# Gathered batched matmul: x[0]'s second pair issued behind the first gather, and the casts of batch 0 reordered

### Which function is being tuned?

```python
def reference(x, itok, T):            # x: (32, 512, 512) f32, itok: (32,) int32, T: (100, 512, 512) f32
    Tb = T[itok - 1]
    return x + jnp.einsum('bij,bjk->bik', Tb, x)
```

### What does the change do?

The second pair of x[0] is issued only once the first gather has begun (its instruction on GpSimd has ended). ScalarE casts the first pair of x[0] chunk by chunk, and casts chunk 1 of T ahead of the second pair of x[0]. VectorE cuts the low parts in the same new order. The counts that the waits use follow from that.

```diff
--- before.py
+++ after.py
@@ -28,10 +28,10 @@
 
 
 
-X_FIRST = (1, 1, 4, 4)
-T_FIRST = (3, 5, 6, 7)
-T0_HALF = 2
-FIRST = 7
+X_FIRST = (1, 2, 6, 6)
+T_FIRST = (4, 5, 7, 8)
+T0_HALF = 3
+FIRST = 8
 EACH = PAIRS * (1 + PAIR)
 
 
@@ -125,10 +125,10 @@
 
 
             sp.wait_ge(zeros_ready, 1)
-            for h in range(PAIRS):
-                sp.dma_start(x_in[0][:, h * PAIR:(h + 1) * PAIR], x_by_pair[0][h]).then_inc(x_pair_loaded[0][h], 16)
-
-
+            sp.dma_start(x_in[0][:, :PAIR], x_by_pair[0][0]).then_inc(x_pair_loaded[0][0], 16)
+
+
+            sp.dma_start(x_in[0][:, PAIR:], x_by_pair[0][1])._wait_ge(gathers_begun, T0_CHUNK0).then_inc(x_pair_loaded[0][1], 16)
             sp.dma_start(x_in[1][:, :PAIR], x_by_pair[1][0])._wait_ge(gathers_begun, T1_PAIR0).then_inc(x_pair_loaded[1][0], 16)
             sp.dma_start(x_in[1][:, PAIR:], x_by_pair[1][1])._wait_ge(gathers_begun, T1_PAIR1).then_inc(x_pair_loaded[1][1], 16)
             sp.dma_start(x_in[2][:], x_by_partition[2])._wait_ge(gathers_begun, T2_WHOLE).then_inc(x_loaded[2], 16)
@@ -245,15 +245,16 @@
             act.wait_ge(zeros_ready, 1)
             nc.scalar.copy(settled[:], zeros[:, :2])
 
-            nc.scalar.copy(x_high[0][:, :PAIR], x_in[0][:, :PAIR])._wait_ge(x_pair_loaded[0][0], 16).then_inc(high_ready, 1)
+            for c in range(PAIR):
+                nc.scalar.copy(x_high[0][:, c], x_in[0][:, c])._wait_ge(x_pair_loaded[0][0], 16).then_inc(high_ready, 1)
             act.wait_ge(t_chunk_loaded[0], 16)
             for h in range(HALVES):
                 columns = slice(h * HALF, (h + 1) * HALF)
                 nc.scalar.copy(t_high[0][:, 0, columns], t_in[0][:, 0, columns]).then_inc(high_ready, 1)
+            nc.scalar.copy(t_high[0][:, 1], t_in[0][:, 1])._wait_ge(t_chunk_loaded[1], 16).then_inc(high_ready, 1)
             nc.scalar.copy(x_high[0][:, PAIR:], x_in[0][:, PAIR:])._wait_ge(x_pair_loaded[0][1], 16).then_inc(high_ready, 1)
-            for c in range(1, TILES):
-                loaded = t_chunk_loaded[1] if c == 1 else t_pair_loaded[0][1]
-                nc.scalar.copy(t_high[0][:, c], t_in[0][:, c])._wait_ge(loaded, 16).then_inc(high_ready, 1)
+            for c in range(PAIR, TILES):
+                nc.scalar.copy(t_high[0][:, c], t_in[0][:, c])._wait_ge(t_pair_loaded[0][1], 16).then_inc(high_ready, 1)
             for b in range(1, BC):
                 s = b % CUTS
                 if b >= CUTS:
@@ -303,14 +304,16 @@
             nc.vector.scalar_tensor_tensor(partition_index[:], matrix[:, 2:], 1.0, partition_row[:],
                                            ALU.mult, ALU.add).then_inc(later_index_ready, 1)
 
-            cut_low_x(0, 0, PAIR)
+            for c in range(PAIR):
+                cut_low_x(0, c, 1)
             for h in range(HALVES):
                 columns = slice(h * HALF, (h + 1) * HALF)
                 nc.vector.tensor_tensor(t_low[0][:, 0, columns], t_in[0][:, 0, columns],
                                         t_high[0][:, 0, columns].bitcast(F32),
                                         ALU.subtract)._wait_ge(high_ready, T0_HALF + h).then_inc(low_ready, 1)
+            cut_low_t(0, 1)
             cut_low_x(0, PAIR, PAIR)
-            for c in range(1, TILES):
+            for c in range(PAIR, TILES):
                 cut_low_t(0, c)
             for b in range(1, BC):
                 for c in range(0, TILES, PAIR):
```

### What did one profiled run look like?

One profiled execution on the slowest core, in us unless ns is written; L12 is line 12 of the kernel. 1 busy time (PEld: TensorE's weight loads), 2 busy tenths in 40 slices (PEclk: granted clock), 3 DMA queues, 4 the chain that ended last, 5 costly groups with the idle time before them and its releaser, 6 DMA issues.

```text
span 63.3 us, 601 instructions; the slowest of 8 cores (62.1 to 63.3 us)
## 1 busy us (share of the span) xinstructions
PE 57.4 (91%) x216; PEld 45.0 (71%) x216; DVE 30.5 (48%) x49; ACT 18.2 (29%) x27; POOL 8.6 (14%) x14
## 2 busy tenths in 40 slices
PE   0999956999999999999999999999999999999900
PEld 0444405888888888888888888888888888889800
DVE  1040066946004939970299999992049040404220
ACT  1800339361019193000996996000000000000000
POOL 3008888881000000000000000000000000000000
PEclk9999999998888888888888888888888888888888
DMA  0298896989999999999996101930000496040621
GB/s 0 40 228 292 248 168 189 217 287 308 287 297 334 339 279 331 331 341 341 362 409 269 72 0 83 419 160 0 0 0 0 176 409 243 14 162 16 212 69 35
DMA packets 3042, 12.62 MB, mean 199 GB/s; under 512 B 480, under 2 KB 736, under 8 KB 2144
## 3 DMA queue, kind: packets, MB, share of 16 engines
q1 hardware_dynamic: 2016, 8.26, 36.4%
q0 software_dynamic: 880, 4.19, 23.8%
q10 hardware_dynamic: 144, 0.13, 0.6%
HBM read 8.39 MB, written 4.19 MB: 199 GB/s over the span
## 4 chain that ended last, share of the span: by engine, by line
PE 79%; DMA 11%; issue 2%; DVE 2%; ACT 1%; ACTq 0%; POOLq 0%
PE y_sum L212 18%; PE y_sum L207 18%; PE y_sum L206 18%; DMA t_in<-table,chunk_index 7%; PE y_sum L238 7%; PE y_sum L237 7%; PE y_sum L234 7%; DMA token<-tokens 3%; PE y_sum L189 2%; PE y_sum L190 1%; PE y_sum L193 1%; DVE y_out L327 1%; ACT t_high L252 1%; DVE chunk_index L298 0%; DVE matrix L296 0%
## 5 line engine op out<-in xcount | busy, mean ns | idle before, releaser
L207 PE MATMUL y_sum<-x_low,t_high 128*128 128x512 f32 x44 | 18.9, 430 | 0.0
L206 PE MATMUL y_sum<-x_high,t_high 128*128 128x512 f32 x44 | 18.9, 429 | 0.0
L276 DVE TENSOR_TENSOR x_low<-x_in,x_high 128x1024 fp32r<-128x1024 f32 x8 | 9.8, 1221 | 13.8 <-ACT x_high L265 8.8
L286 DVE TENSOR_TENSOR y_out<-y_sum,x_in 128x512 f32<-128x512 f32 x15 | 9.5, 682 | 10.0 <-PE y_sum L238 6.4
L212 PE MATMUL y_sum<-x_high,t_low 128*128 128x512 f32 x44 | 13.4, 433 | 0.0
L212 PEld LDWEIGHTS y_sum<-x_high,t_low 128*128 128x128 f32 x44 | 9.6, 218 | 1.9
L206 PEld LDWEIGHTS y_sum<-x_high,t_high 128*128 128x128 f32 x44 | 9.5, 216 | 1.9
L207 PEld LDWEIGHTS y_sum<-x_low,t_high 128*128 128x128 f32 x44 | 9.5, 216 | 1.9
L281 DVE TENSOR_TENSOR t_low<-t_in,t_high 128x512 fp32r<-128x512 f32 x15 | 9.7, 684 | 0.9 <-ACT t_high L256 0.9
L265 ACT CAST x_high<-x_in 128x1024 fp32r<-128x1024 f32 x6 | 6.3, 1048 | 12.3 <-DMA x_in<-x 11.6
L179 PE MATMUL y_sum<-zeros 128*128 128x512 f32 x12 | 7.4, 778 | 1.5 <-DVE zeros L289 1.5
(11 more groups left out here) (28 smaller groups left out, 16.8 us busy)
## 6 DMA issues: line engine op xcount, KB each, us to landing
out<-y_out SPq DMA_DIRECT2D x3, 1024.0 KB, 4.3
x_in<-x SPq DMA_DIRECT2D x4, 512.0 KB, 7.4
x_in<-x SPq DMA_DIRECT2D x2, 1024.0 KB, 18.9
out<-y_out SPq DMA_DIRECT2D x3, 256.0 KB, 3.9
out<-y_out SPq DMA_DIRECT2D x1, 128.0 KB, 2.6
out<-y_out ACTq DMA_DIRECT2D x1, 128.0 KB, 2.4
t_in<-table,pair_index POOLq DMA_INDIRECT x3, 10.6
t_in<-table,chunk_index POOLq DMA_INDIRECT x2
```

What stands on the lines that cost most here:

```text
L206: first = nc.tensor.matmul(y_sum[s][:, m], high, x_high[s][:, c], start=(c == 0), stop=False)
L207: second = nc.tensor.matmul(y_sum[s][:, m], high, x_low[s][:, c], start=False, stop=False)
L276: nc.vector.tensor_tensor(x_low[b % CUTS][:, c:c + tiles], x_in[b][:, c:c + tiles], x_high[b % CUTS][:, c:c + tiles].bitcast(F32), ALU.sub ...
L286: nc.vector.tensor_tensor(y_out[b][:, m], y_sum[b % CUTS][:, m], x_in[b][:, m], ALU.add)._wait_ge(product_ready, b * TILES + m + 1).then_i ...
```

### What were the times without the change?

| quantity | value |
|---|---|
| time, median of 3 runs | 64.79 us (64.48 to 64.86) |
| the profiled execution | 65.13 us, of which the span of the slowest core is 63.3 us |
| spans of the eight cores | 62.1 to 63.3 us |
| granted TensorE clock, mean | 0.851 to 0.855 |
| TensorE matmul busy | 57.4 us, 91% of the span, 216 matmul records |
| VectorE, ScalarE, GpSimd busy | 30.5, 18.2 and 8.6 us |
| HBM traffic | 8.39 MB read, 4.19 MB written, 199 GB/s over the span |

### Did it help?

New time over old: 0.915, so faster.

The changed kernel took 60.53 us (median of 10 executions, 59.15 to 65.31), the kernel before beside it 64.72 us (64.25 to 66.58). The ratio is 0.915, 95% interval 0.905 to 0.925: faster. It leaves out executions in which single cores or a die ran at a lower granted clock than the rest; this matters here, since that clock turns out to make the difference.

A forecast was written before the change was run, and what follows sets the result against it. TensorE runs gapless once begun, so its start and later gaps bound the time. Up to 1.24 us gained at the start was limited by batch 1's slack, 1.31 - 0.4 = 0.9; about half gave 64.79 - 0.4 = 64.4 us, range 63.7 to 65.2.

The forecast's parts named there:

- chunk 0 of T should land by about 8.3 us: Start on core 5: with x[0]'s second pair, 512 KB, held back, T's chunk 0 lands by about 8.3, not 9.53 us.
- up to 1.24 us sooner: TensorE's start on core 5: first real matmul, at 10.08 us before, limited only by the warm-up's end at 8.84.
- The gain of 0.4 us: Whole kernel: slowest core gains about half of core 5's remaining 0.9 us, 64.79 to 64.4 us, as landings differ among cores.
- the 0.9 us of slack left to core 5 at batch 1: Batch 1's low x on core 5: 1.31 us of slack less 0.4 us of later landing.
- core 4 kept only 0.06 us: Batch 1's low x on core 4: ready at 21.92, wanted at 22.38; 0.46 us of slack less 0.4.
- The hole in the transfers: DMA engines, 0.95 busy at 5 to 6 us, idle between x[0]'s pairs; later data lands 0.4 us later after partial refill.
- The slack of 1.31 us: Batch 1 on core 5 before the change: low x ready at 21.07 us, wanted at 22.38.
- Splitting x's first cast and casting T's chunk 1 earlier cost nothing on this path: Casts at the start: their splitting and new order add no time on the path through TensorE's start and batch 1.
- The strongest slower way: Batch 1: hole not refilled, x 1.0 us later, a core like core 4 stalls 0.5 us more: 65.3 us; no separate chance.

### Why was the prediction wrong?

**The main cause of the measured gain is TensorE's granted clock, and the prediction had no term for it.** It took 64.4 us for the likeliest time, 0.4 us less than before; 60.53 us was measured. In the first pair of traces the kernel before fell to 0.81 of full clock on all eight cores near 14 us and stayed there, and the changed kernel was granted 1.00. A chunk of 12 matmuls takes 3.15 us at the one and 2.72 us at the other, about 6.0 us over the 14 chunks concerned. The sum had simply kept 0.81 for both, though the table before showed a mean clock of 0.85 on every core.

**The kernel before alone, unchanged, spans the whole of that difference.** On five chips it took 59.14, 59.30, 63.00, 64.04 and 64.34 us; on one of them, executions of it with all cores near 1.00 took 58.8 to 59.1 us and those in which a pair of cores fell 64.0 to 65.1 us. A null, the same program under another name, had a median of 64.59 us on that chip, where the changed kernel had 59.81. At equal clock the reordering is a loss: on that chip the ratio is 1.012 (1.006 to 1.018), on another two executions with every core near 1.00 were 1.3% above the mean of six of the kernel before. On a third, where all cores fell and rose with either kernel, it is 0.997 (0.993 to 1.001).

**Whether the change spares the clock is partly answered.** With the second pair's transfer late, behind the first or the second gather, some pair fell in 4 of 15 executions on a chip where it fell in 12 of 19 with the transfer early; on another the changed kernel had 1 of 6 against 4 of 11. With that transfer moved alone it was 5 of 6 against 11 of 11, or 7 of 24 pairs against 25 of 44. The first measurement had 4 of 12 against every one of 10 by their times (64.25 us and more). All four point the same way, but counted by executions only the last is far from chance, if both kernels ran on one chip there; the 4 of 15 is on the edge of it and the other two are within it. So the late transfer probably makes the fall rarer on some chips. But on one chip all executions fell with either kernel, and on another none of 13 fell with the kernel before, while 2 of 11 did with the new casts alone. What in the changed schedule would do it was not isolated and stays open. VectorE, for one, is busy 2.10 us instead of 3.00 us between 10 and 14 us on core 2 of the first two traces; but on the chip where all cores fell it was busy 1.03 to 2.10 us in that stretch on the eight cores of the changed kernel, and they fell all the same. The chip of the first measurement is not known, and in no later set did the kernel before fall on all cores and the changed one on none.

**That chunk 0 of T should land by about 8.3 us failed.** The prediction held that taking x[0]'s second pair out of the way frees chunk 0 and starts TensorE up to 1.24 us sooner. Chunk 0 was cast from 9.07 us on average against 9.22, and the first real matmul moved by 0.12 us. The second pair is issued when the gather's instruction ends, so its data comes while the gather's own is still on its way: 1.49 MB had been moved by 10 us against 1.64 before, most of the lost bytes back already. With the transfer behind the second gather, chunk 0 was cast from 8.07 us and TensorE started at 8.72 instead of 9.71 us. So the collision was real and the change moved it too little to dissolve it. The Trainium skill (DMA: Bandwidth & Descriptors, section Queues, rings and completion order) says that each DMA engine takes turns between the queues with work, packet by packet; by that rule x, on SyncE's queue, slows a gather on GpSimd's that was begun before it, and the 1.1 us between these two kernels agrees.

**The gain of 0.4 us did not follow from its own terms either.** It was half of the 0.9 us of slack left to core 5 at batch 1, the slowest core. By the same sum core 4 kept only 0.06 us, and its span was 0.1 us shorter, so the slowest core could have gained no more than about 0.15 us.

**The hole in the transfers was foreseen and undersized.** It was put at 0.4 us of delay for what follows; batch 1's first x was cast 0.5 us later in the first two traces (18.63 against 18.15) and 0.7 us later on one common chip (18.68 against 17.98). The slack of 1.31 us that it was set against was read at a clock of 0.81. At 1.00, core 5 of the unchanged kernel had 1.15 us and core 7 none; in the changed kernel core 5 waited 0.28 us for batch 1's low x.

**That "Splitting x's first cast and casting T's chunk 1 earlier cost nothing on this path" named the wrong risk.** The new order of the casts is indeed free (alone, with both pairs of x[0] issued at once: 0.997, 0.993 to 1.001). But the late transfer makes chunk 1 itself late, from 10.21 us with the new casts alone to 11.76 us: TensorE's rows show a wait of 0.2 to 0.6 us for it on several cores, up to 1.3 us with the transfer later still. Only the path into batch 1 had been followed. How much of this lateness is the hole and how much is the second pair sharing the engines with chunk 1 was not separated.

**The strongest slower way, 65.3 us by batch 1's x landing 1.0 us late with no refill,** had part of the mechanism. At equal clock the kernel is slower, by 0.7 to 0.8 us, but x was only 0.5 to 0.7 us late, most of the hole was refilled, and the wait for chunk 1 stands beside the one for x.

### What carries over to other kernels?

Before predicting a gain on a kernel that runs on all cores, read the granted clock by stretch: where it is below 1.00, the time of every later matmul hangs on something that the schedule does not fix, and a difference of some per cent between two kernels is read only among executions, and on cores, of equal clock. A ratio that leaves out the largest drops can still hold smaller ones: here one or two cores at 0.971 in three of four executions made 1.3% look like 2.4%. Repeat on another chip, with a null beside it, before crediting a change with a gain that its own waits cannot account for. Delaying a transfer until a gather's instruction has ended did not get it out of the gather's way, and what was queued behind it came later, chunk 1 by 1.5 us and batch 1's x by 0.5 to 0.7 us.

### What did the runs show of the hardware that was not expected?

The clock falls by pairs of cores, 0 and 1 to 6 and 7. In every execution with a fallen core its partner had fallen too, while the other six could keep 1.00 to the end. The level is 0.81 in every such fall of which there is a trace, and on one chip the clock came back to 1.00 near 40 us and on some cores fell again. Which chip it is, or what else differed between the sets, matters more in the five sets than anything changed here: a pair fell in 0 of 13, 4 of 11, 6 of 11, 11 of 11 and 23 of 23 executions of one program.

The Trainium skill (TensorE: Matmul & The Clock Gate, section Seeing it yourself) tells of a peak-current limit that takes a whole die to 13/16 of 2.4 GHz when three of its cores run dense matmuls, and advises to budget that clock for all-core kernels. The level agrees with the 0.81 here. The unit does not: a pair fell and the other pair of its die stayed at 1.00. Nor does the budget: with all eight cores at dense matmuls, every core kept nearly 1.00 in all 13 executions of the kernel before on one chip.

Apart from that, a single core can drop to 1.2 GHz after a pause between warm-up and first real matmul. The three traces with such a drop show pauses of 1.90, 1.94 and 2.55 us, and the first of them took 4.33 us instead of 2.83 us for chunk 0. Cores with the mean clock of such a drop, about 0.97, were found in 9 of 23 executions with the transfer behind the first gather and in 7 of 65 with it early, on the four chips where it can be told; with it behind the second gather, where TensorE starts a microsecond sooner, in none of 8. That is a further price of the change, beside the 1.2 to 1.3% at equal clock.
